# Loops over a register written out step by step, on three engines of a four-layer graph network

## The chip, the cores and the metric

One core of a Trainium2 chip runs the whole program. The metric is device time in microseconds (us) of one execution; three runs are taken and their median is compared. The engines are PE (TensorE, matrix products), ACT (ScalarE), DVE (VectorE), POOL (GpSimd) and SP (SyncE); each has its own instruction stream, and they meet only through semaphores.

## The reference, cut to what matters

Four graph layers follow each other on 100,000 nodes of 64 features with 25,000 edges (sorted by destination), each with a residual sum and a layer norm behind it:

```python
x = _layernorm(x + L0(x, edge_attr_16, src, dst, ...))   # edge attention: softmax over the edges of a node
x = _layernorm(x + L1(x, src, dst, ...))                 # three mean-aggregation layers, each norm + relu + residual
x = _layernorm(x + L2(x, edge_attr_4, src, dst, ...))    # two rounds of messages, each through a GRU cell
x = _layernorm(x + L3(x, edge_attr_32, src, dst, ...))   # two-layer message net, mean over a node's edges
```

Only nodes that are the destination of an edge get anything from their neighbours. For every other node the four layers are a chain of small dense products of its own row.

## The kernel before, in words

Work is cut into tiles of 1,024 rows, held as 128 partitions x 512 columns (two halves of 64 features). There are 25 edge tiles (`TE`) and 98 node tiles. The kernel runs nine phases one after the other: `src` (the dense chain for the source node of each edge), `d0` (attention), `d1` to `d3` (the three mean layers), `d4` and `d5` (the two GRU rounds), `d6a` (messages of the last layer) and `d6b` (their means, scattered to the output). In all phases but the last, batches of two node tiles, which take no part in the graph, run interleaved with the edge tiles and fill their waiting time.

A phase is a sequence of steps. `STEP` says what a step holds: in `src` and `d0` four edge tiles and two node batches; in `d1` to `d6a` eight edge tiles and one node batch; in `d6b` four edge tiles. The function `take_turns` writes one step for one engine: it merges the rounds of the edge pairs and of the node batches in a fixed order. Each engine (PE, ACT, DVE) calls `each_step`, which places the steps: an optional first step written out by itself (`peel`, L356), a hardware loop over the steps in between (`eng.Fori`, L358), and a last step with the single left-over edge tile (L360). `src` and `d0` have six full steps, `d1` to `d6a` three, `d6b` six. PE peels the first step in `src`; DVE peels in `d6a` and `d6b`; ACT peels nowhere.

Inside the loop `t` is a register of the engine. Every wait whose count depends on the step is an expression of it, so the engine computes a value and then waits for it, as in L385 and L411:

```python
eng.wait_ge(S[k], t * turns[ph, k] + (base[ph, k] + ...))
eng.wait_ge(loaded[b], t * (4 * LOADS[ph]) + (before(LOADS, ph, b) + 16 * LOADS[ph]))
```

Helpers that hold these waits: `wait` (L378, for nodes L382, for edges L385), `wait_before` (L396), `wait_loaded` (L411), `wait_stored` (L419, L421) and the scans (L1178). A loop's own register work and its branch are booked on L358.

The code that stands at a step's edge: at the end of a step the node stream does its last norm (`row_norm`: ACT L792 and L797, DVE L1057, L1066 and L1074). At the start of a step in `src`, PE has turned the gathered rows (L499), ACT copies them from PSUM (L824, first the two edge tiles into X from PA, then the two node tiles into X from PB), and PE's first product is `PA<-X,centre` (L522) of the node tiles. In `d0` ACT copies XS (L858), and DVE's first work is the four comparisons that make SAME (L1204, L1205), then the node norm (L1050), the attention's slopes (L1215 to L1221), and the node layer (L1098, L1103, L1109). ACT loads a table of functions by hand (L752) where a stage needs another; at the start of each step `fresh` (L852) forgets which one is loaded. A further load appears in the trace on L824, which the program did not write.

POOL issues the indirect gathers (L1717), the index lookups and the final scatter (L1789) in loops of its own, and SP all other transfers, also in loops; neither uses `each_step`.

Of the kernel before, what the change touches and what calls it, by code (L numbers as in the profile page):

```python
# [42 lines left out]
def build(nc, a, out):  # L43
# [3 lines left out]
    TE = -(-E // TILE)  # L47
# [101 lines left out]
    with ExitStack() as ctx:  # L149
# [167 lines left out]
        def take_turns(ph, t, edge_rounds, node_rounds, fresh, last=False):  # L317

            fours, batches = STEP[ph]
            pairs = [(t, range(0, 1))] if last else [(t + i * B, bs) for i in range(fours)
                                                     for bs in (range(0, 2), range(2, B))]
            if last:
                batches = last_batches(ph)
            fresh()

            edges_of = [iter(edge_rounds(at, bs)) for at, bs in pairs]
            nodes_of = [iter(node_rounds((t, j))) for j in range(batches)]

            n_edge, n_node = (ROUNDS[ph] - 1) * len(pairs) + 1, (ROUNDS["nodes"] - 1) * batches + bool(batches)

            stretch = n_edge if last else n_node
            order = sorted([((i + 0.5) / n_edge, 0, i) for i in range(n_edge)]
                           + [((i + 0.6) / stretch, 1, i) for i in range(n_node)])
            if ph in BEHIND and not last:

                order = [x for i in range(n_edge)
                         for x in [(0, 0, i)] + [(0, 1, None)] * (i % (ROUNDS[ph] - 1) in BEHIND[ph])]
                assert sum(nodes for _, nodes, _ in order) == n_node  # L340
                places = iter(range(n_node))
                order = [(0, nodes, next(places) if nodes else i) for _, nodes, i in order]
            for _, nodes, i in order:
                streams, rounds = (nodes_of, ROUNDS["nodes"]) if nodes else (edges_of, ROUNDS[ph])
                k, joint = i // (rounds - 1), i % (rounds - 1) == 0
                if joint and k > 0:
                    next(streams[k - 1])
                if k < len(streams):
                    next(streams[k])
            for stream in edges_of + nodes_of:  # L350
                assert next(stream, "over") == "over"

        def each_step(eng, ph, edge_rounds, node_rounds=None, peel=False, fresh=lambda: None):

            size = STEP[ph][0] * B
            if peel:  # L356
                take_turns(ph, 0, edge_rounds, node_rounds, fresh)
            with eng.Fori(size if peel else 0, TE - size, size) as t:  # L358
                take_turns(ph, t, edge_rounds, node_rounds, fresh)
            take_turns(ph, TE - 1, edge_rounds, node_rounds, fresh, last=True)  # L360

# [93 lines left out]
        def _(pe):  # L455
# [148 lines left out]
            def nodes_of(ph):  # L604
                return lambda t: chain(NODES[ph], t, range(B, B + M), "any", False)

            each_step(pe, "src", lambda t, bs: chain("src", t, bs, "any", True), nodes_of("src"), peel=True)

            level = {"d0": 1, "d4": 5, "d5": 6}
# [22 lines left out]
            def d0(t, bs):  # L632
# [13 lines left out]
                yield  # L646
            phase_over("src", 6)
            each_step(pe, "d0", d0, nodes_of("d0"))

            def turn_src(ph, t, bs):  # L650
# [5 lines left out]
            def sage_phase(ph, i):  # L656
                def rounds(t, bs):
                    turn_src(ph, t, bs)
                    yield
                    sage_layer(ph, t, bs, i, [], True)  # L660
                    yield
                    if i == 2:
                        norm_of(ph, t, bs, 4, [(wc["wfc"], Y), (centre[:, :], X)], ["added2"])
                        yield
                        turn_out(ph, t, bs, X, "edge", 4, "normed4")
                    else:
                        turn_out(ph, t, bs, Y, "edge", 2 + i, f"added{i}")
                    yield
                each_step(pe, ph, rounds, nodes_of(ph))
# [1155 lines left out]
```

## Time and profile before

| | |
|---|---|
| time, median of 3 runs | 4864.11 us (4863.36 to 4866.91) |
| profiled execution: time, span | 4868.64 us, 4866.8 us |
| PE busy, share of the span | 3884.0 us, 80% |
| DVE, ACT, POOL busy | 3098.3 us (64%), 2709.4 us (56%), 2523.6 us (52%) |
| mean granted TensorE clock | 0.923 of full speed |
| instructions in the trace | 54053 |

Busy time counts only work of the engine itself. Register arithmetic, branches and waiting are no busy time; they show as idle time ahead of the next instruction, with the name of what ended it. "issue" there means that nothing the profile shows ended the wait.

### The profile page before, as it was taken

The page shows a single profiled execution, that of the slowest core. Times are in us where ns is not written, and L with a number is a line of the kernel's source. Part 1 is how long each engine was busy: PE and PEld are TensorE (multiplying, and loading weights), DVE is VectorE, ACT ScalarE, POOL GpSimd, SP SyncE. Part 2 cuts the span into 40 slices and gives each one's busy share as a digit, 9 for nine tenths or more (in the row PEclk, how much of TensorE's full clock was granted, in tenths as well). Part 3 has the DMA queues.
Part 4 walks back from the last instruction along what each step waited for, and adds up shares of the span by engine and source line. Part 5 has one row for each costly group of instructions (what it writes and reads, how often), then busy time and mean ns, then how long its engine had stood idle before and what let it go on. Part 6 is the DMA issues. An engine that isn't in the chain of part 4 may idle for free.

```text
span 4866.8 us, 54053 instructions
## 1 busy us (share of the span) xinstructions
PE 3884.0 (80%) x11439; PEld 1820.8 (37%) x11439; DVE 3098.3 (64%) x4476; ACT 2709.4 (56%) x4050; POOL 2523.6 (52%) x2768
## 2 busy tenths in 40 slices
PE   4989999898778878776888879988887888788531
PEld 2444444443333333332433334433333333344431
DVE  3766766776777777774767767766665666554431
ACT  2766666666576665663545555655555565555210
POOL 5344243334777776405747756635533443277376
PEclk9999999999999989998999999999998999999765
DMA  4211111112322323116965635523432433243430
GB/s 60 51 59 50 52 61 48 59 48 43 76 71 71 82 56 80 51 61 100 147 132 132 165 96 162 173 80 100 106 98 79 125 98 100 63 119 102 134 119 32
DMA packets 615180, 430.81 MB, mean 89 GB/s; under 512 B 428656, under 2 KB 431898, under 8 KB 614968
## 3 DMA queue, kind: packets, MB, share of 16 engines
q1 hardware_dynamic: 462473, 360.80, 24.9%
q0 software_dynamic: 76800, 64.99, 8.4%
q10 hardware_dynamic: 75714, 3.14, 1.6%
q14 instruction: 156, 1.27, 0.1%
q8 instruction: 37, 0.61, 0.1%
HBM read 252.30 MB, written 180.01 MB: 89 GB/s over the span
## 4 chain that ended last, share of the span: by engine, by line
PE 25%; issue 10%; POOL 9%; ACT 7%; DVE 6%; DMA 0%; POOLq 0%; DVEq 0%; ACTq 0%; SPq 0%
PE PA L522 10%; PE PB L513 6%; POOL rows L1717 6%; POOL out L1789 3%; PE PB L522 2%; ACT Z L769 1%; ACT R L769 1%; PE PA L554 1%; PE PA L546 1%; PE PA L492 1%; ACT R L760 1%; DVE AG L1179 1%; PE PA L499 1%; ACT L752 1%; ACT R L762 1%
## 5 line engine op out<-in xcount | busy, mean ns | idle before, releaser
L1717 POOL DMA_INDIRECT rows<-table,gi x1000 | 984.3, 984 | 383.0 <-issue 281.3
L513 PE MATMUL PB<-R,mean_block 128*128 128x512 f32 x1726 | 912.7, 645 | 159.2 <-ACT R L760 144.6
L762 ACT ACTIVATE R<-PB,eps 128x512 f32<-128x512 f32 x863 | 593.1, 687 | 348.6 <-PE PB L513 348.1
L1717 POOL DMA_INDIRECT rows<-in_x,gi x600 | 605.3, 1009 | 212.7 <-issue 170.7
L513 PEld LDWEIGHTS PB<-R,mean_block 128*128 128x128 f32 x1726 | 293.5, 198 | 755.0 <-issue 579.4
L522 PE MATMUL PA<-Y,wcentred 128*128 128x512 f32 x888 | 470.4, 633 | 86.4 <-DVE Y L1109 86.4
L760 ACT ACTIVATE R<-PA,bcent 128x512 f32<-128x512 f32 x569 | 381.9, 687 | 273.5 <-PE PA L522 265.5
L1119 DVE SCALAR_TENSOR_TENSOR R<-PA,bias,R 128x512 f32<-128x512 f32 x296 | 220.1, 750 | 469.5 <-PE PB L557 237.3
L1050 DVE SCALAR_TENSOR_TENSOR X<-PA,bcent,R 128x512 f32<-128x512 f32 x321 | 239.4, 750 | 414.7 <-ACT R L762 405.3
L522 PE MATMUL PA<-X,centre 128*128 128x512 f32 x592 | 325.2, 651 | 106.1 <-ACT X L824 105.9
L760 ACT ACTIVATE R<-PA,node_bcent 128x512 f32<-128x512 f32 x294 | 199.8, 687 | 375.1 <-PE PA L522 374.8
L1669 POOL COPY gi<-src_slot 128x8 int32 (+1 forms) x125 | 42.3, 338 | 673.1 <-PE PA L499 233.0
L784 ACT ACTIVATE R<-R,bias 128x512 f32<-128x512 f32 x296 | 212.6, 722 | 203.6 <-DVE R L1119 135.9
L492 PE MATMUL PA<-wcentred,X 128*128 128x128 f32 x984 | 166.1, 310 | 171.5 <-DVE AG L1382 167.8
L752 ACT ACT_TABLE_LOAD x234 | 300.2, 1283 | 4.2
L522 PEld LDWEIGHTS PA<-Y,wcentred 128*128 128x128 f32 x888 | 167.6, 200 | 295.0 <-issue 232.2
L522 PE MATMUL PB<-X,wraw 128*128 128x512 f32 x542 | 265.2, 609 | 6.4 <-ACT R L762 2.1
L1789 POOL DMA_INDIRECT out<-rows_o,gv x200 | 207.2, 1036 | 106.3 <-issue 55.0
L1776 POOL DMA_INDIRECT rows<-table,gi x200 | 206.5, 1033 | 76.7 <-issue 55.8
L1695 POOL DMA_INDIRECT gv<-node_slot,mi x200 | 207.5, 1037 | 74.3 <-issue 54.4
L1687 POOL DMA_INDIRECT node_slot<-gv,mi x200 | 205.7, 1028 | 76.2 <-issue 54.0
L792 ACT ACTIVATE R<-Z 128x512 f32<-128x512 f32 x123 | 77.1, 631 | 295.2 <-DVE Z L1057 294.3
(274 smaller groups left out, 7568.7 us busy)
## 6 DMA issues: line engine op xcount, KB each, us to landing
SAME<-same_d SPq DMA_DIRECT2D x175, 256.5 KB
table<-rows_o SPq DMA_DIRECT2D x150, 256.0 KB
table<-rows_o SPq DMA_DIRECT2D x300, 128.0 KB
X<-state SPq DMA_DIRECT2D x150, 256.0 KB
DEG<-inv_degree_d SPq DMA_DIRECT2D x100, 256.0 KB
rows<-in_x SPq DMA_DIRECT2D x98, 256.0 KB, 3.9
out<-rows_o SPq DMA_DIRECT2D x98, 256.0 KB, 2.7
state<-X SPq DMA_DIRECT2D x75, 256.0 KB
```

Of the source, the lines that this page charges most:

```text
L492: last = mm(bank[b][:, q * P:(q + 1) * P], tokens, w, start=(k == 0), stop=(k == len(pairs) - 1))
L513: mm(PB[b][:, :], mean_block[:, :], R[b][:, :], start=True, stop=True)\
L522: last = mm(bank[b][:, :], w, st[b][:, :], start=(k == 0), stop=(k == len(pairs) - 1))
L752: nc.scalar.preload_act_table_set(which)
L760: lambda b: fn(R[b][:, :], PA[b][:, :], ACT.Square, bias=centre_bias(ph, l)))
L762: lambda b: fn(R[b][:, :], PB[b][:, :], ACT.Abs_reciprocal_sqrt, bias=eps[:, :]))
L784: lambda b: fn(R[b][:, :], R[b][:, :], ACT.Tanh, bias=bcol[f"ih_n{r}"]))
L1050: v.scalar_tensor_tensor(dst[b][:, :], PA[b][:, :], centre_bias(ph, l), R[b][:, :], ALU.add, ALU.mult)\
L1119: v.scalar_tensor_tensor(R[b][:, :], PA[b][:, :], bcol[f"hh_n{r}"], R[b][:, :], ALU.add, ALU.mult)\
L1695: g.indirect_dma_start(gv[b][:, k:k + 1], None, node_slot, column_of(mi[b], k))\
L1717: g.indirect_dma_start(to[b][:, c * D:c * D + D], None, from_, column_of(gi[b], 8 * k + j))\
L1789: g.indirect_dma_start(out, column_of(gv[b], j), rows_o[b][:, c * D:c * D + D], None, bounds_check=N - 1, oob_is_err=False).then_inc(scatt ...
```

## The change

In `each_step` the hardware loop is replaced by a loop of the program that writes the kernel. `t` is then a plain number, every step of every phase stands in the instruction stream by itself, and all waits have constant values. The end of the range is written differently; both run the same steps. POOL's and SP's loops stay.

```diff
             size = STEP[ph][0] * B
             if peel:
                 take_turns(ph, 0, edge_rounds, node_rounds, fresh)
-            with eng.Fori(size if peel else 0, TE - size, size) as t:
+            for t in range(size if peel else 0, TE - 1, size):
                 take_turns(ph, t, edge_rounds, node_rounds, fresh)
             take_turns(ph, TE - 1, edge_rounds, node_rounds, fresh, last=True)
```

## Rows read from the trace of the kernel before

**Rows 1.** PE's waits over the whole span: total us, times, longest.

```profile
PE PA L522 <- ACT X L824: 105.9, 44, 7.9
PE PA L522 <- DVE Y L1109: 86.4, 47, 5.4
```

**Rows 2.** The chain that ended last within d1, by line.

```profile
by line: POOL rows L1717 59.4%; issue 29.9%; DMA rows<-table,gi 3.8%; POOL gi L1669 2.4%; PE PA L492 0.8%; DVE rows_o L1074 0.5%; POOLq L1669 0.5%; PE PA L499 0.4%; PE PA L522 0.3%; DVE X L1050 0.3%; POOLq L405 0.3%; DVE Z L1057 0.3%; ACT R
```

**Rows 3.** DVE's waits: unexplained ones in d0, and for the scatter in d6b.

```profile
DVE rows_o L1074 <- DMA out<-rows_o,gv: 93.6, 19, 10.1
...
DVE SAME L1204 <- issue: 32.6, 5, 7.1
```

**Rows 4.** ACT's waits that nothing in the profile ended: total us, times, longest.

```profile
ACT L824 <- issue: 13.0, 5, 2.8
...
ACT R L760 <- issue: 3.6, 1, 3.6
```

**Rows 5.** Line L824, its table loads: count, duration min/median/max, first and last start.

```profile
L824 ACT ACT_TABLE_LOAD  x6: 1283/1283/1283, 77.2 to 966.1; - x6
```

**Rows 6.** ACT in order of time at a looped step edge of src.

```profile
430.33 0.30 ACT L797 ACTIVATE V<-V,eps 128x8 f32<-128x8 f32 x1 [0.30 <-DVE V L1066]
433.13 1.28 ACT L824 ACT_TABLE_LOAD   x1 [2.50 <-issue]
434.43 1.08 ACT L824 ACTIVATE X<-PA 128x512 f32<-128x512 f32 x2
```

**Rows 7.** ACT in order of time where src's loop is left.

```profile
1140.35 0.30 ACT L797 ACTIVATE V<-V,eps 128x8 f32<-128x8 f32 x1 [0.30 <-DVE V L1066]
1140.56 0.58 ACT L824 ACTIVATE X<-PA 128x512 f32<-128x512 f32 x1
```

**Rows 8.** PE's first product behind each of these two edges.

```profile
436.15 3.75 PE L522 MATMUL PA<-X,centre 128*128 128x512 f32 x4 [7.63 <-ACT X L824]
...
1141.77 3.75 PE L522 MATMUL PA<-X,centre 128*128 128x512 f32 x4 [3.67 <-ACT X L824]
```

**Rows 9.** Stretches of lowered clock: length, PE busy, clock, DMA share, GB/s.

```profile
430.80:441.04 10.24, 4.89 (x6) 0.50 0.46 130
1140.78:1147.60 6.82, 5.83 (x7) 0.50 0.57 176
```

**Rows 10.** DVE in order of time at a looped step edge of d0.

```profile
1542.04 0.69 DVE L1204 TENSOR_TENSOR SAME<-IDS 64x513 f32<-64x513 int32 x1 [7.14 <-issue]
```

**Rows 11.** PE behind node layer 0 in d0's first step and in a looped one.

```profile
1254.11 1.10 PE L522 MATMUL PA<-Y,wcentred 128*128 128x512 f32 x2 [2.01 <-DVE Y L1109]
...
1562.36 1.10 PE L522 MATMUL PA<-Y,wcentred 128*128 128x512 f32 x2 [3.39 <-DVE Y L1109]
```

**Rows 12.** ACT in order of time at the same edge of d0.

```profile
1533.78 0.30 ACT L797 ACTIVATE V<-V,eps 128x8 f32<-128x8 f32 x1 [0.60 <-DVE V L1066]
1534.19 1.09 ACT L858 ACTIVATE XS<-PA 128x512 f32<-128x512 f32 x2
```

**Rows 13.** Register arithmetic of the edge and node waits: count, duration, first and last start.

```profile
L382 DVEq ALU_OP  x894: 40/40/52, 87.8 to 4527.2; - x179
L382 PEldq ALU_OP  x851: 32/32/42, 259.1 to 4525.2; - x171
L382 ACTq ALU_OP  x672: 35/35/42, 82.3 to 4522.3; - x168
...
L385 DVEq ALU_OP  x804: 40/40/40, 91.3 to 4785.7; - x161
L385 PEldq ALU_OP  x757: 32/32/36, 263.8 to 4785.0; - x190
L385 ACTq ALU_OP  x591: 35/35/44, 80.6 to 4790.6; - x197
```

**Rows 14.** DMA queues of instructions: packets, MB, share of 16 engines.

```profile
q14 instruction: 156, 1.27, 0.1%
q8 instruction: 37, 0.61, 0.1%
```

## The prediction

> **What bounds the kernel now.** I read the waits of PE first, because PE is the busiest engine (80% of the span). The reader is to see that PE is kept waiting mostly by ACT's copies into X and by DVE's node layers, not by transfers [rows 1]. Then I asked which phases PE does not set. Within d1 the chain of work that ended last runs through POOL's gathers for 59% [rows 2], and in d6b DVE waits for the scatter, 93.6 us in 19 waits [rows 3]. d1 and d6b, and d2, which does the same gathers as d1, therefore follow POOL, whose loops are not touched; I count nothing there. src, d0, d3, d4, d5 and d6a follow PE, ACT and DVE.
>
> Next came the waits that nothing in the profile ended, since register work and branches are no busy time. On DVE there is one large entry: SAME, 32.6 us in 5 waits [rows 3]. On ACT there are two: L824, 13.0 us in 5 waits, and one single wait of 3.6 us on L760 that I can't place [rows 4]. Five is the number of times that a loop of six steps jumps back. L824 is the first work of a step in src on ACT, SAME that of a step in d0 on DVE. So the two phases with the longest bodies pay at each jump; ACT's jumps in d0 and all jumps of the later phases leave no such entry. I take the idle time to be the code of the body being brought in again behind the jump. The table loads on L824, six of 1.283 us, stand in src alone [rows 5].
>
> **src: the jump and the table load.** At a looped edge ACT starts its last small norm at 430.33, idles 2.50 us, loads a table, and makes the first copy at 434.43 [rows 6]. Where the loop is left and the last step follows in straight code, the same norm starts at 1140.35 and the copy at 1140.56, with no table load between them [rows 7]. That is 4.10 us against 0.21 us: 3.89 us for one edge, in one and the same trace. PE feels all of it: its first product waits for these copies, with a gap of 7.63 us at the looped edge and 3.67 us at the exit [rows 8]. Written out, every edge is like the exit. The table load goes too, as the exit shows: after straight code the table is known, only the very first step keeps its load. Sum over five edges: 13.0 us of jump and 5 x 1.283 = 6.4 us of loads, 19.4 us.
>
> A part is given back by the clock. PE's granted clock is at its lower level (1.2 GHz) behind both edges. At the looped edge PE works 4.89 us in that stretch, at the exit 5.83 us [rows 9]: with the shorter gap PE resumes earlier and does more at half speed. At half speed half of it is lost, so 0.5 x (5.83 - 4.89) = 0.5 us an edge, 2.4 us for five. Net for src: 17.0 us (bounds 7, reasoned below, and 19.4). DVE's own jump in src costs nothing before or after: its first work of the step waits for ACT and PE several microseconds later.
>
> **d0: DVE's jump.** DVE stands for 7.14 us before SAME [rows 10]. ACT and PE go on meanwhile, and DVE then works without a pause through the slopes and node layer 0, which PE waits for: 3.39 us in this step. The first step of d0 comes in without a jump, and there PE waits 2.01 us at the same place [rows 11]. So a jump costs PE 1.38 us at this place, 6.9 us for five. But DVE also waits for PE and ACT further on in the step, where a lead can run out. Bounds 0 and 6.9 us; I take 4, a little above the middle, since the stretch right behind is still set by DVE.
>
> The Trainium skill ("Runtime: NRT & Kernel Launch", Instruction fetch mechanics) says that a taken branch to code outside the two blocks an engine holds forces a fetch of the target block before execution goes on. The trace agrees that such a stall exists; by one fetch of 2.50 us, as ACT's, DVE would stand for 2.5 us, its lead would be gone before PE needs it, and the total gain would be 23.6 us instead of 27.6. The row has 7.14 us, more than one, and the row decides.
>
> **Edges of the other loops.** ACT at an edge of d0: 0.41 us from the start of the small norm to the next copy [rows 12], against 0.21 us in straight code [rows 7]: 0.20 us for the register step, the branch and the restart. On the path in d0 (5) and in d3, d4, d5 and d6a (2 each): 13 x 0.20 = 2.6 us (bounds 0 and 2.6).
>
> **Register arithmetic.** The two lines that hold most waits account for 1698 operations of 40 ns on DVE, 1608 of 32 ns on PE and 1263 of 35 ns on ACT [rows 13]: 67.9 + 51.5 + 44.2 = 163.6 us if each were on the path, which is the upper bound; below it is 0. Nearly all run while the engine executes the instruction before, which hides them (a full tile on DVE takes 0.69 us [rows 10]). If that cover is gone, one costs its 32 to 40 ns once more, with the wait it feeds. They matter where an engine has run dry and a second wait follows the first. Such gaps hardly show: beside the entries named above ACT and DVE list almost no idle time without a cause [rows 3, 4]. The truth is near the lower bound; I take 4 us, about 100 operations on the path at 35 to 40 ns. No wait, transfer or queue is added or moved; SP's and POOL's order stays.
>
> **The sum.** 17.0 + 4.0 + 2.6 + 4.0 = 27.6 us. The profiled execution took 4868.6 us, 1.8 us more than its span and 4.5 us more than the median of the runs; it becomes 4841.0, and the median 4864.1 - 27.6 = 4836.5 us.
>
> **Rivals.**
> Slower: straight code has to be brought in too. PE's stream is then about three times as long: src holds two of its six full steps now, d0 and d6b one or two of six, the rest one of three. If the 37 larger packets [rows 14] are PE's, some 75 come on top. If PE stood at each crossing as ACT does at a jump, 2.5 us, that is 190 us: 5027 us. It decides from 27.6 / 75 = 0.37 us a crossing. Against it: the same trace holds much straight code (the peeled step, all first passes, all last steps), and idle time without a cause sits at the jumps, but for one 3.6 us [rows 4]. For it: on PE a written-out src and d0 were never run.
 By the first statement this rival's price is near nothing; no run here shows it for all of PE's code.
>
> The jump's cost stays: ACT's next step isn't there yet when it is reached in straight code either. Then only the loads (6.4 us), the edges (2.6) and the arithmetic (4.0) are won: 13.0 us, 4851 us. The exit edge speaks against it [rows 7].
>
> Given back: PE runs slow through the whole 3.89 us gained at an edge, losing 1.95 us of each, and d0, the other edges and the arithmetic give nothing: 19.4 - 9.7 = 9.7 us at the best, and about 7 us with the 2.4 of above: 4857 us, no difference that can be told. For it: the exit's lower clock did last long after PE resumed [rows 9]; against it: not that long.
>
> More is won: a quarter of the register arithmetic is on the path, 41 us instead of 4: a gain of 64.5 us, 4800 us. For it: chains from engine to engine are tight in d3 to d6a; against it: the missing idle time.
>
> **How the numbers follow.** About 0.2%, 9.7 us, is what can be told from no change here: under 4854.4 us is faster, over 4873.8 us slower. Forecast 0.66 (its own range 4816 to 4852, from a gain of 12 to 48 us: src at 10 with little else, or all upper bounds and some 20 us of arithmetic), more won 0.12, the jump's cost stays 0.06, given back 0.10, slower 0.06. Faster: 0.66 + 0.12 + 0.06 = 0.84; same 0.10; slower 0.06. The range 4810 to 4856 takes in the forecast, the jump that stays, most of what is given back and the near side of more won; it leaves out about 0.18.
>
> **What the profile after would show.** Right: no entry of L824 or SAME without a cause; one table load on L824 instead of six; PE's gap at each edge of src about 3.7 us instead of 7.6; no branches of L358; PE's wait for Y in d0 shorter by a microsecond a step; d1, d2 and d6b as long as before. src should be shorter by some 17 us, d0 by 4 to 8, all the rest together by a few. The prediction is wrong if PE, ACT or DVE show idle time without a cause spread over the straight code, if src's edges keep a gap over 5 us, or if steps of d3 to d6a shorten by more than 1 us each.

## The result and the profile after

The changed kernel takes 4851.32 us (median of 7 runs, 4846.5 to 4856.89), the kernel before, on the same chip, 4865.44 us (7 runs). The ratio is 0.9971, 95% interval 0.9961 to 0.9981: 14.1 us less. 27.6 us less were forecast. The time lies in the forecast range and on its side, but half of the gain is missing. The profiled execution took 4856.89 us, with a span of 4855.1 us.

First the stages, each from the first node row product of one phase to that of the next (lengths in us, from the windows of the two traces):

| | start | src | d0 | d1 | d2 | d3 | d4 | d5 | d6a | d6b |
|---|---|---|---|---|---|---|---|---|---|---|
| before | 163.3 | 971.5 | 1081.0 | 374.5 | 319.8 | 361.9 | 457.2 | 519.8 | 306.5 | 311.3 |
| after | 166.2 | 951.7 | 1069.9 | 376.7 | 317.7 | 361.6 | 464.6 | 521.6 | 312.9 | 312.2 |

Four of these windows of the kernel before, src, d0, d4 and d6a, and then all behind d0 (columns: stretch, length, TensorE's busy time with its count, its granted clock, DMA share, GB/s):

```profile
163.30:1134.80 971.50, 887.84 (x2634) 0.96 0.17 53
1134.80:2215.80 1081.00, 860.17 (x2276) 0.92 0.26 66
...
3272.00:3729.20 457.20, 377.14 (x1166) 0.96 0.37 98
...
4249.00:4555.50 306.50, 258.96 (x929) 0.96 0.39 108
...
2215.80:4866.80 2651.00, 2045.22 (x6258) 0.91 0.45 113
```

The same windows of the changed kernel:

```profile
166.20:1117.90 951.70, 888.28 (x2635) 0.97 0.18 55
1117.90:2187.80 1069.90, 853.21 (x2276) 0.93 0.27 67
...
3243.80:3708.40 464.60, 382.59 (x1166) 0.94 0.37 96
...
4230.00:4542.90 312.90, 265.88 (x929) 0.95 0.38 105
...
2187.80:4855.10 2667.30, 2069.36 (x6258) 0.90 0.45 112
```

src is 19.8 us shorter, d0 11.1. At the end of d0 the changed kernel is 28.0 us ahead, all that was forecast for the whole kernel. Then 16.3 us are lost: d4 is 7.4 us longer, d6a 6.4, d1 2.2, d5 1.8 (d2 is 2.1 shorter). Over d1 to d6b TensorE's busy time rises from 2045.2 to 2069.4 us, for the same 6258 instructions. So it is not idle time that grew there; the same matmuls ran more often at the lower of TensorE's two clocks, 1.2 GHz. 2.9 us are lost at the start. All of these are single profiles, and phases whose code is the same move by several microseconds from one profile to the next; the experiments show how far.

Now the entries on which the forecast stood. Waits of TensorE in the changed kernel (total, times, longest), which answer to [rows 1]:

```profile
PE PA L522 <- DVE Y L1109: 88.4, 50, 5.4
PE PA L522 <- ACT X L824: 85.8, 44, 3.7
```

The wait for ScalarE's copies is 20.1 us shorter and its longest falls from 7.9 to 3.7 us. The wait for VectorE's node layers has not become shorter.

All waits of ScalarE and VectorE that nothing in the profile ended, which answer to [rows 3, 4]:

```profile
ACT R L760 <- issue: 2.1, 1, 2.1
ACT R L792 <- issue: 1.0, 4, 0.3
ACT R L762 <- issue: 0.5, 3, 0.2
ACT X L824 <- issue: 0.5, 1, 0.5
...
DVE Y L1109 <- issue: 0.4, 1, 0.4
```

The 13.0 us of L824 and the 32.6 us of SAME are gone. TensorE has four such waits in the changed kernel, 6.8 us in all. The two largest, 3.7 us on L499 and 2.2 us on L522, both in d4, end 0.10 us after VectorE's work on their inputs, so they are waits for VectorE that the view does not name.

ScalarE at an edge of src (start, duration, idle time before it), which answers to [rows 6], and TensorE's first product behind it, which answers to [rows 8]:

```profile
427.03 0.30 ACT L797 ACTIVATE V<-V,eps 128x8 f32<-128x8 f32 x1 [0.29 <-DVE V L1066]
427.23 1.07 ACT L824 ACTIVATE X<-PA 128x512 f32<-128x512 f32 x2
...
428.93 2.79 PE L522 MATMUL PA<-X,centre 128*128 128x512 f32 x4 [3.72 <-ACT X L824]
```

0.20 us from the last small norm to the first copy instead of 4.10, and a gap of 3.72 us instead of 7.63: each edge is like the exit [rows 7, 8].

The one table load that is left on L824 is at the start. ScalarE there, in the changed kernel:

```profile
81.85 1.28 ACT L824 ACT_TABLE_LOAD   x1 [81.85 <-PE PA L499]
83.14 1.09 ACT L824 ACTIVATE X<-PA 128x512 f32<-128x512 f32 x2
```

and in the kernel before:

```profile
77.23 1.28 ACT L824 ACT_TABLE_LOAD   x1 [77.23 <-DVE edges L1020]
80.55 0.60 ACT L824 ACTIVATE X<-PA 128x512 f32<-128x512 f32 x1 [2.03 <-PE PA L499]
```

With the loop the first load ran while ScalarE still waited for TensorE. Written out, it stands behind that wait, on the path. That is 1.28 of the 2.9 us; the wait itself also ended 1.3 us later in this profile (81.85 against 80.55 us). The start took 162.0 to 163.8 us in the eight profiles with ScalarE's loop in src and 162.7 to 166.2 us in the ten with the load behind the wait.

VectorE's first work in a step of d0, and TensorE's first two waits for Y in that step, which answer to [rows 10, 11]:

```profile
1513.96 0.68 DVE L1204 TENSOR_TENSOR SAME<-IDS 64x513 f32<-64x513 int32 x1
...
1539.53 1.10 PE L522 MATMUL PA<-Y,wcentred 128*128 128x512 f32 x2 [1.94 <-DVE Y L1109]
...
1548.00 1.22 PE L522 MATMUL PA<-Y,wcentred 128*128 128x512 f32 x1 [3.89 <-DVE Y L1109]
```

The second wait of the same step in the kernel before:

```profile
1570.83 2.08 PE L522 MATMUL PA<-Y,wcentred 128*128 128x512 f32 x2 [2.51 <-DVE Y L1109]
```

The jump is gone and the first wait falls from 3.39 to 1.94 us. The next one, a node layer later, grows from 2.51 to 3.89. Together they are 5.83 us, against 5.90 before: in this step nearly nothing is left of the jump.

The instruction queue that grew, which answers to [rows 14] (with TensorE alone written out it carries 96 packets too, with ScalarE and VectorE alone 37, so it is TensorE's):

```profile
q8 instruction: 96, 1.57, 0.1%
```

### The profile page after: what moved, and what is told of

Same layout as the page of the kernel before. It is cut to its first block, busy times and chain, and to the rows that moved or that the text cites. A ratio compares the mean times of both kernels' runs of the same rounds, so it can differ in the third digit from the quotient of the medians.

```text
span 4855.1 us, 48457 instructions
## 1 busy us (share of the span) xinstructions
PE 3904.0 (80%) x11439; PEld 1830.3 (38%) x11439; DVE 3095.4 (64%) x4476; ACT 2699.0 (56%) x4045; POOL 2524.1 (52%) x2768
## 4 chain that ended last, share of the span: by engine, by line
PE 28%; issue 8%; POOL 8%; ACT 7%; DVE 6%; DMA 1%; POOLq 0%; DVEq 0%; SPq 0%; ACTq 0%
PE PA L522 11%; PE PB L513 6%; POOL rows L1717 5%; POOL out L1789 3%; PE PB L522 3%; ACT Z L769 1%; ACT R L769 1%; PE PA L554 1%; PE PA L492 1%; ACT L752 1%; PE PA L546 1%; PE PA L499 1%; ACT R L760 1%; DVE AG L1179 1%; DVE EF L1179 1%
## 5 line engine op out<-in xcount | busy, mean ns | idle before, releaser
L522 PE MATMUL PA<-Y,wcentred 128*128 128x512 f32 x888 | 477.6, 642 | 88.4 <-DVE Y L1109 88.4
L522 PE MATMUL PA<-X,centre 128*128 128x512 f32 x592 | 326.9, 654 | 85.8 <-ACT X L824 85.8
L522 PEld LDWEIGHTS PA<-Y,wcentred 128*128 128x128 f32 x888 | 169.3, 203 | 296.9 <-issue 230.3
L522 PE MATMUL PB<-X,wraw 128*128 128x512 f32 x542 | 264.7, 608 | 5.9 <-ACT R L762 1.9
```

What stands on the lines that cost most here:

```text
L522: last = mm(bank[b][:, :], w, st[b][:, :], start=(k == 0), stop=(k == len(pairs) - 1))
```

## The experiments

Two theories at first. A: the loss in d1 to d6a is TensorE's clock, which falls at gaps that were there before; where it falls depends on when the gaps come, not on how the code is written. B: the steps written out cost time of their own in the later phases. Theories C and D came up on the way.

Most kernels differ from the kernel before in one place, by a condition (a phase, an engine) that chooses the form of the steps; only the condition is given below:

```diff
-            with eng.Fori(size if peel else 0, TE - size, size) as t:
-                take_turns(ph, t, edge_rounds, node_rounds, fresh)
+            if CONDITION:
+                for t in range(size if peel else 0, TE - 1, size):
+                    take_turns(ph, t, edge_rounds, node_rounds, fresh)
+            else:
+                with eng.Fori(size if peel else 0, TE - size, size) as t:
+                    take_turns(ph, t, edge_rounds, node_rounds, fresh)
```

Every ratio is to the kernel before on the same chip, with its 95% interval.

**The change once more.** No edit.

> The changed kernel once more, unchanged, for how far its times and its clock spread. Theory A (src and d0 win about 28 us; the 16 us lost afterwards are PE's granted clock falling more often in d1, d4, d5 and d6a at gaps that are not longer than before, which comes out differently from one execution to the next): ratio near 0.997 again, but the low-clock time of d4, d5 and d6a in this profile differs from that of the first profile (51, 55 and 34 us there) by ten microseconds or more, and the step lengths of d4 with it. Theory B (the steps written out cost time of their own in the later phases): the same phases take the same time in this profile as in the first, within 2 us each.

Ratio 0.9975 [0.9966, 0.9984], 12.1 us less (11 runs, 4837.3 to 4864.6; the kernel before spread over 4860.2 to 4869.5). d4 took 464.5 us again, d1 373.8 instead of 376.7, d6a 309.2 instead of 312.9. So d4 repeats, as B said, and other phases don't; A misses too, since the time at the lower clock in d4 and d5 differs by about 3 us and not by ten; the times of this kernel spread over three times as many microseconds as those of the kernel before on this chip.

**Only src and d0.** CONDITION is `ph in ("src", "d0")`.

> Only src and d0 are written out, on all three engines; d1 to d6b keep their loops. Theory B (written-out steps of d1 to d6b cost some 13 us of their own): the whole 28 us of src and d0 less 3 us at the start stay, ratio 0.9945 to 0.995 (about 4840 us). Theory A (the loss there is PE's clock, which follows when PE's gaps come and not whether the steps are written out): the gain is the same as with all phases written out, 10 to 20 us, ratio 0.996 to 0.998, with d4 to d6a longer than in the kernel before although their code is the same.

0.9954 [0.9940, 0.9967], 23.9 us less; d4 457.7 us. Writing out less wins more. A in its first form (a gain of 10 to 20 us here too) falls.

**Only d1 to d6b.** CONDITION is `ph not in ("src", "d0")`.

> Only d1 to d6b are written out; src and d0 keep their loops. Theory B: slower by about 13 us, ratio 1.0027, with the loss in d4 and d6a. Theory A: within 5 us of the kernel before (ratio 0.999 to 1.001): the loops of these phases cost next to nothing, and writing them out neither. My forecast on record counted 1.6 us of loop edges here and part of 4 us of register arithmetic: a gain of 2 to 4 us.

1.0015 [1.0006, 1.0024], 7.4 us more; d4 461.2 us, d6a 313.3. The rest of the loops, which I had priced as a gain, cost time when written out.

**ScalarE in src alone.** CONDITION is `ph == "src" and eng.engine == nc.scalar.engine`.

> Only ScalarE's steps of src are written out; every other loop stays, TensorE's and VectorE's in src too. If the gain of src is ScalarE's jump and its table load alone, src is shorter by 18 to 20 us as with everything written out (951.7 against 971.5 us), and the time before src's first product is 3 us longer, since the table load then stands behind the first wait: a net 14 to 17 us at the end of src. If TensorE's or VectorE's jumps had a part in it, src is shorter by less than 15 us. What is left at the end depends on the later phases: 5 to 17 us, ratio 0.9965 to 0.999.

0.9957 [0.9944, 0.9971], 23.6 us less: one engine in one phase wins as much as src and d0 on three. src took 945.6 us, 25.9 less than with its loop where 18 to 20 were expected, and 6.1 less than with all engines written out there; the start 166.0 us.

**The same with the loads put back.** As the last, and

```diff
-            each_step(act, "src", lambda t, bs: chain("src", t, bs, True), nodes_of("src"), fresh=fresh)
+            each_step(act, "src", lambda t, bs: chain("src", t, bs, True), nodes_of("src"),
+                      fresh=lambda: (nc.scalar.preload_act_table_set(RSQRT), fresh()))
```

> ScalarE's steps of src alone are written out, and each of them begins with a table load set by hand, where the loop had its own: the jump is gone and the loads are back. If my split of the edge (2.60 us of jump and 1.283 us of load, one after the other on the path) holds, src takes 5 x 1.283 = 6.4 us more than with ScalarE's steps alone written out (945.6 us), about 952 us, and the start is back at 163.3 us, since the first load is again ahead of the first wait. Rival: the load is hidden behind TensorE once the jump is gone; src stays at 946 us. Over all: ratio 0.9962 to 0.9975.

ScalarE and TensorE at an edge of src in this kernel:

```profile
425.56 0.30 ACT L797 ACTIVATE V<-V,eps 128x8 f32<-128x8 f32 x1 [0.30 <-DVE V L1066]
425.87 1.28 ACT L855 ACT_TABLE_LOAD   x1
427.17 1.08 ACT L824 ACTIVATE X<-PA 128x512 f32<-128x512 f32 x2
...
428.89 3.59 PE L522 MATMUL PA<-X,centre 128*128 128x512 f32 x4 [5.15 <-ACT X L824]
```

TensorE's gap is 1.43 us longer than without the load (3.72): the load is on the path, as forecast, and the jump makes up the rest of the 7.63. src takes 954.8 us, 9.2 more than without the loads, of which 6.4 are the loads' own time; the start is back at 161.6. The whole kernel shows none of it: 0.9955 [0.9942, 0.9969].

**VectorE in d0 alone.** CONDITION is `ph == "d0" and eng.engine == nc.vector.engine`.

> Only VectorE's steps of d0 are written out: its jump of 7.1 us in front of SAME goes, five times. On record I took 4 us for it (bounds 0 and 6.9). If that holds, d0 takes 1074 to 1077 us instead of 1081 and the ratio is 0.9985 to 0.9995; rival: the lead is lost further on in the step, or in the clock, d0 stays within 1.5 us of 1081 and the ratio within 0.001 of 1.

d0 took 1077.1 us, 4.0 less than before, the size forecast, but this decides nothing: in the nine profiles that keep all of d0's loops it took 1073.3 to 1081.0 us (1076.7 with ScalarE's src alone written out). TensorE's idle time in d0 is the lowest of all here, 215 us against 220 to 227 with all loops, and its busy time the highest, 862 us. The ratio is 0.9993 [0.9984, 1.0002]. The first wait for Y in the edge's step is 1.92 us here and the second 3.89, as in the changed kernel.

**ScalarE in src, one table load ahead of it.** As for ScalarE alone, and

```diff
-            each_step(act, "src", lambda t, bs: chain("src", t, bs, True), nodes_of("src"), fresh=fresh)
+            need_tables(RSQRT)
+            each_step(act, "src", lambda t, bs: chain("src", t, bs, True), nodes_of("src"), fresh=lambda: None)
```

> ScalarE's steps of src alone are written out, and the table they all share is loaded once by hand ahead of the first wait: the load behind the first wait goes (2.7 us at the start: 166.0 back to 163.3 us), and so does the second one, which each of the seven steps has behind its first copies (L752, 1.283 us) if it is on the path there. Theory: src falls from 945.6 us by 0 to 9 us; the copy into X, TensorE's product of X and the load run beside each other, so I expect 2 to 4 of it. Ratio 0.9940 to 0.9957; rival: what is gained comes back through the clock and the ratio stays at 0.9957 or above.

0.9934 [0.9921, 0.9948], 32.2 us less (4833.4 us): better than both kernels. The start is back at 163.5 us; src takes 942.5 us. ScalarE at the start in this kernel:

```profile
77.98 1.28 ACT L752 ACT_TABLE_LOAD   x1 [77.98 <-DVE edges L1020]
81.45 0.60 ACT L824 ACTIVATE X<-PA 128x512 f32<-128x512 f32 x1 [2.19 <-PE PA L499]
```

The load is again under the wait. Against ScalarE alone 8.6 us more are won in the runs (on another chip); 5.6 us of them lie at the start and in src in the profiles, the rest in phases whose code is the same.

**More work at the start of d4.** The changed kernel, and in the first step of d4, ahead of the product of the messages:

```diff
+                    for b in bs if ph == "d4" and isinstance(t, int) and t == 0 and bs == range(0, 2) else ():
+                        wait(pe, ph, "times_degree", t, b)
+                        for _ in range(3):
+                            mm(PA[b][:, :], wat[f"msg_s{r}"], AG[b][:, :], start=True, stop=True)
```

> The changed kernel, everything written out, with six products more on TensorE (1.3 us at full clock) in the first step of d4 alone, ahead of the product of the messages; their result is overwritten. Theory A (d4 is longer by 7 us because TensorE's gap of 2.87 us in its first step comes 1.4 us earlier against the changes of the granted clock: it then falls at 32.8 us from d4's first mark, and does not in the kernel with loops): the work added brings the gap back to where the loops have it, the fall at 32.8 us goes, and d4 takes 455 to 461 us instead of 464.6, shorter with more work. Theory B (the written-out steps are slower by themselves): d4 takes 464.6 + 1.3 = 466 us, with the same low-clock stretches.

A miss for both: d4 took 471.5 us, 6.9 more for 1.3 us of work. The clock no longer fell at 32.8 us from d4's first mark, but at 39.7. 0.9980 [0.9971, 0.9989].

**TensorE held at the start of d4.** The changed kernel, and

```diff
             pe.wait_ge(ones_set, 1)
+            for _ in range(5): pe.wait_ge(ones_set, 1)
             gru_phase("d4", 0)
```

> Everything written out, and TensorE held at the start of d4 by five more waits for a count that is already reached, about 0.4 us: with loops it began d4 0.36 us later behind the same memset of VectorE (gap of 4.20 us against 3.87), since the loop's registers are set there. Theory A, now with a place: the 0.36 us that the change saves there let the granted clock rise sooner (3.4 us of low clock at the start of d4 against 6.8), TensorE then reaches its gap of 2.87 us 1.4 us earlier, and the clock falls behind that gap in every step. Held back, d4 is again as with loops: gap 4.2 to 4.3 us, 6.8 us of low clock at the start, steps of about 127.2 and 126 us, d4 457 to 459 us instead of 464.6. Theory B (written-out steps are slower by themselves): d4 stays at 464 to 465 us.

TensorE's first work of d4 here:

```profile
3243.24 1.94 PE L499 MATMUL PA<-ident,rows 128*128 128x128 f32 x8 [4.07 <-DVE edges L1349]
```

and the window of d4:

```profile
3236.90:3694.20 457.30, 375.46 (x1167) 0.97 0.37 98
```

The gap is 4.07 us; counted in the same way it is 4.03 with loops and 3.70 in the changed kernel. The clock at the start and the length are as A forecast: with waits added and nothing taken away, d4 is 7.3 us shorter than in the changed kernel and as long as with loops. 0.9959 [0.9943, 0.9975], 24.7 us less. This is one profile, of the fastest of six runs that lie between 4832.7 and 4853.7 us.

**TensorE in d4 alone.** CONDITION is `ph == "d4" and eng.engine == nc.tensor.engine`.

> The kernel before, with TensorE's steps of d4 alone written out. Theory A: the gap at the start of d4 is 3.9 us instead of 4.2, the low clock there lasts 3.4 us instead of 6.8, and d4 takes 461 to 466 us instead of 457.2, so that this kernel is slower than the one before by 4 to 8 us (ratio 1.0008 to 1.0016) although all it does is to leave out register work. Theory B, that the loss comes from ScalarE's or VectorE's code: d4 stays at 457 us and the ratio within 0.0005 of 1.

The gap is 3.70 us and the low clock at the start is the short one, as forecast, but d4 takes 457.4 us and the ratio is 1.0000 [0.9991, 1.0009]. So the start of d4 alone doesn't decide.

**d1 to d6b on ScalarE and VectorE.** CONDITION is `ph not in ("src", "d0") and eng.engine != nc.tensor.engine`.

> d1 to d6b written out on ScalarE and VectorE alone; TensorE keeps all its loops. Theory A: TensorE enters d4 as before (gap 4.2 us), d4 stays at 457 to 458 us, and of the 7 us that writing out d1 to d6b on all three engines cost (ratio 1.0015) at least half is gone: ratio 0.9995 to 1.0008. Theory B (ScalarE's or VectorE's written-out code costs it): ratio 1.0015 as with all three, d4 at 461 us or more. For d6a I have no place: 306 us if TensorE's code decides there too, 313 us if not.

1.0020 [1.0011, 1.0029], 9.6 us more; d4 464.5 us with TensorE's loop and gap of 4.03 us. The loss goes with ScalarE's or VectorE's steps, as B placed it.

**TensorE in all phases.** CONDITION is `eng.engine == nc.tensor.engine`.

> TensorE's steps of all phases written out, ScalarE and VectorE keep their loops. The rival of straight code that has to be brought in (2.5 us at each of 75 crossings, 190 us) would show here alone, with idle time without a cause on TensorE spread over all phases. By both theories there is none of it: src stays at 971 us and d0 at 1080 us, since their jumps are ScalarE's and VectorE's. Theory A adds 4 to 8 us in d4, ratio 1.0005 to 1.002; Theory B, which blames the other two engines, nothing: ratio 0.9995 to 1.0005.

0.9989 [0.9980, 0.9999], 6.6 us less, neither theory's number; src 971.6, d0 1080.9, d4 457.4 us. TensorE's only wait without a cause in this kernel:

```profile
PE PA L499 <- issue: 3.7, 1, 3.7
```

It is the gap at the start of d4, behind VectorE's memset. There is no idle time at crossings.

**Other holds at the start of d4,** four kernels. Theory C: written-out steps of d4 cost 7 us, and only a hold that copies the loop's own entry takes it back. One or thirteen more waits in the changed kernel, six or thirteen in the kernel before:

```diff
             pe.wait_ge(ones_set, 1)
+            for _ in range(1): pe.wait_ge(ones_set, 1)
```

> Everything written out, TensorE held at the start of d4 by one more satisfied wait, about 0.1 us (gap of about 3.8 us in front of the first turn of d4, 3.70 without it and 4.07 with five). Theory A (a few tenths of a microsecond decide where TensorE's gaps fall against the changes of the clock, for written-out steps and loops alike): the low clock at the start of d4 lasts 3.4 us as without the hold, and d4 lies anywhere between 456 and 467 us. Theory C (written-out steps of d4 cost 7 us, and only the very hold that copies the loop's own entry takes it back): d4 at 464 to 465 us.

> The same with thirteen more waits, about 0.8 us: gap of 4.4 to 4.6 us. Theory A: the low clock at the start of d4 lasts 6.8 us, as with every gap of 4.0 us or more so far, and d4 lies between 455 and 467 us whatever the hold adds by itself. Theory C: 464.6 + 0.8 = 465.4 us.

> The kernel before, all loops, with six more satisfied waits of TensorE at the start of d4, about 0.3 us: gap 4.3 us instead of 4.03. Theory A: loops are as sensitive: d4 changes by more than the hold itself in one direction or the other in at least one of the two kernels of this kind. Theory C: d4 at 457.2 + 0.3 = 457.5 us.

> The kernel before with thirteen more satisfied waits of TensorE at the start of d4, about 0.8 us: gap 4.8 us. Theory A: see the run with six; d4 between 452 and 466 us. Theory C: d4 at 457.2 + 0.8 = 458.0 us.

Written out, d4 took 464.0 us with one (gap 3.81) and 464.4 us with thirteen (gap 4.52), C's numbers within 1 us. With loops it took 460.7 with six (gap 4.38) and 461.0 with thirteen (gap 4.70), 3.5 us more than in the kernel before, as A allowed. But d4 with all its loops and no hold took 457.2 to 457.7 us in four profiles and 460.8 in two (VectorE's d0 alone written out; ScalarE's src with one load ahead), so the holds need not be the cause. Ratios: 0.9956 [0.9939, 0.9972], 0.9962 [0.9949, 0.9976], 1.0008 [0.9998, 1.0018], 1.0009 [0.9999, 1.0018]. The written-out form sits at the long end.

**The place, D.** Theory D: the loss comes from one edge, where ScalarE is sooner, TensorE's next wait longer, and the clock falls behind that wait. In the second and third step of d4 ScalarE's written-out form goes with one difference at the edge: TensorE's gap in front of the first product is 0.71 or 0.72 us in the eight profiles with ScalarE's steps written out and nothing added to them, and 0.99 to 1.32 us in the eleven with ScalarE's loop. TensorE in the third step of d4 with loops, from the first product on:

```profile
3533.56 1.95 PE L522 MATMUL PA<-X,centre 128*128 128x512 f32 x4 [1.02 <-ACT X L824]
3536.05 1.96 PE L513 MATMUL PB<-R,mean_block 128*128 128x512 f32 x4 [0.53 <-ACT R L760]
3539.78 1.12 PE L522 MATMUL PA<-AG,wraw 128*128 128x512 f32 x2 [1.78 <-DVE EF L1179]
3540.74 1.02 PE L522 MATMUL PA<-W,wraw 128*128 128x512 f32 x2
```

In the changed kernel:

```profile
3508.62 1.96 PE L522 MATMUL PA<-X,centre 128*128 128x512 f32 x4 [0.71 <-ACT X L824]
3511.11 1.96 PE L513 MATMUL PB<-R,mean_block 128*128 128x512 f32 x4 [0.53 <-ACT R L760]
3515.25 1.75 PE L522 MATMUL PA<-AG,wraw 128*128 128x512 f32 x2 [2.19 <-issue]
3516.80 1.91 PE L522 MATMUL PA<-W,wraw 128*128 128x512 f32 x2
```

ScalarE is 0.31 us sooner, TensorE waits 0.41 us longer for VectorE's scans at the next place, and behind that wait a pair of matmuls takes 1.91 us instead of 1.02: the clock has fallen. (The row names no cause for the 2.19 us; VectorE's second scan into EF ends at 3515.15, 0.10 us ahead of the product.) Giving the 0.3 us back, in two ways. First the changed kernel with a small copy of ScalarE at the start of each step of d4 (`spare` is a tile of its own):

```diff
-                each_step(act, ph, rounds, nodes_of(ph), fresh=fresh)
+                each_step(act, ph, rounds, nodes_of(ph), fresh=lambda: (
+                    fresh(), r == 0 and fn(spare[:, :], bcent[:, 0:8], ACT.Copy)))
```

> Everything written out, and ScalarE makes one small copy (128x8 into a tile nobody reads, about 0.30 us) at the start of each step of d4. Theory D: written out, ScalarE's copies into X come 0.30 us sooner at each edge of d4 (TensorE's gap in front of them 0.88 us against 1.18 with loops), TensorE then waits 0.41 us longer for VectorE's scans in front of the messages (2.35 against 1.95 us), and behind that longer gap the granted clock falls at 12 to 13 us of the step, which none of the kernels with ScalarE's loop shows. The small copy gives the 0.30 us back: gaps of about 1.2 and 1.95 us, no fall at 12 to 13 us in any step, d4 at 457 to 461 us instead of 464.6, with an instruction more. Theory C (the written-out form costs it): d4 at 464.6 us or more.

The copy gave only part of it back, and the clock fell as before. TensorE in the third step:

```profile
3509.51 1.96 PE L523 MATMUL PA<-X,centre 128*128 128x512 f32 x4 [0.94 <-ACT X L825]
...
3515.92 1.76 PE L523 MATMUL PA<-AG,wraw 128*128 128x512 f32 x2 [1.97 <-issue]
```

and the window of d4:

```profile
3243.70:3708.40 464.70, 382.59 (x1167) 0.94 0.37 96
```

d4 stays at 464.7 us, 0.9970 [0.9959, 0.9980]. It is no test of the gaps of 1.0 and 1.8 us, which it didn't reach.

Second, ScalarE's loop in d4 itself. CONDITION is `not (ph == "d4" and eng.engine == nc.scalar.engine)`.

> Everything written out but ScalarE's steps of d4, which keep their loop. Theory D: the gaps at the edges of d4 are 1.18 and 1.95 us, the clock does not fall at 12 to 13 us of any step, d4 takes 457 to 461 us (457.4 where TensorE alone was written out) instead of 464.6. Theory C, with the cost in VectorE's or TensorE's written-out steps: 464 to 465 us.

TensorE in the third step of d4:

```profile
3505.59 1.95 PE L522 MATMUL PA<-X,centre 128*128 128x512 f32 x4 [1.02 <-ACT X L824]
...
3511.92 1.10 PE L522 MATMUL PA<-AG,wraw 128*128 128x512 f32 x2 [1.88 <-DVE EF L1179]
3512.85 1.02 PE L522 MATMUL PA<-W,wraw 128*128 128x512 f32 x2
```

and the windows of d4 and of all behind d0:

```profile
3240.50:3701.40 460.90, 380.04 (x1167) 0.95 0.37 97
...
2191.30:4834.10 2642.80, 2047.71 (x6258) 0.91 0.45 113
```

The gaps of the loop are back, the pair takes 1.02 us, the third step 126.1 us instead of 128.5, d4 460.9 instead of 464.6. The second step still took 128.5, from falls at other gaps. All behind d0 takes 2642.8 us instead of 2667.3, and the kernel 0.9947 [0.9933, 0.9960], 27.7 us less: with ScalarE's loop in d4 kept, the change is worth what was forecast for it. The runs tell it from the kernel with ScalarE's copy on the same chip (4833.4 to 4844.5 us against 4845.3 to 4857.1). But the place explains little of it: of the 24.5 us behind d0 only 3.7 lie in d4; 10.5 lie in d6a, 7.1 in d1 and 2.2 in d5, whose code is that of the changed kernel.

And the longer wait is not enough to make a step longer. With five waits at the start of d4 TensorE's edges have the same gaps, and the clock falls behind the second one (granted 0.51 of full speed from 3505.2 to 3508.6 us). The wait, then the third step whole and what is left of it behind that fall:

```profile
3503.92 1.10 PE L522 MATMUL PA<-AG,wraw 128*128 128x512 f32 x2 [2.19 <-DVE EF L1180]
...
3491.90:3618.10 126.20, 105.85 (x345) 0.99 0.36 97
3508.60:3618.10 109.50, 92.59 (x290) 1.00 0.30 78
```

The same two stretches in the changed kernel:

```profile
3503.20:3631.70 128.50, 108.72 (x346) 0.96 0.35 95
3518.90:3631.70 112.80, 96.46 (x292) 0.97 0.29 76
```

The step with the five waits takes 126.2 us, as with loops, since the clock does not fall again in it. In the changed kernel it falls twice more. What decides on these later falls was not found.

The stretch behind d0 in the profiles of all kernels, with ScalarE's steps of d4 in the form named (lowest to highest):

| ScalarE's steps of d4 | profiles | behind d0 | d4 |
|---|---|---|---|
| loop, other engines' forms various | 11 | 2642.8 to 2654.1 us | 457.2 to 461.0 us |
| written out, with the hold of five waits | 1 | 2646.8 us | 457.3 us |
| written out, the other eight | 8 | 2657.1 to 2667.3 us | 461.2 to 471.5 us |

The table does not single out ScalarE's d4: in ten of the eleven kernels of its first row ScalarE and VectorE keep their loops in all of d1 to d6b, and in all nine others both are written out there. Only the last kernel parts the two.

## Why the prediction missed

**The step that failed: the edges of the other loops (2.6 us) and the register arithmetic (4.0 us) were counted as gains behind d0, and TensorE's clock there at nothing.** The forecast put ScalarE's 0.20 us at an edge on the path in d0 and d3 to d6a. Behind d0 these terms were 1.6 us and part of the 4.0; writing out d1 to d6b alone measured a loss of 7.4 us (1.0006 to 1.0024). In d4 the edge is saved, 0.31 us, but it isn't on the path: the next wait, for VectorE's scans, takes it back in full (0.41 us; the two gaps are 2.80 us with loops and 2.90 written out). Of the register arithmetic nothing shows: TensorE's idle time behind d0 is 594.9 to 600.8 us in all profiles but that of the kernel before (605.8), and 598 us on average in either form. What grew is its busy time, 2045.2 to 2069.4 us: the clock. In d4 a step of 126.0 us takes 128.5, with a fall of the clock behind the longer wait and two more later. That the longer wait is the cause of the loss is not shown, since the step with five waits has it and takes 126.2. I had a clock term and the rival "given back", but priced both from src's edges alone, where the gap gets shorter; in d4 one gap gets shorter and the next longer.

**src, 17.0 us:** right in size, with one cost left out. TensorE's idle time in src falls by 20.2 us, where jumps and loads were forecast at 19.4, and it is 63 to 64 us in every profile with ScalarE's src written out and no load put back. The phase got 19.8 us shorter, but the start 2.9 us longer, which I had not counted: I wrote that the very first step keeps its load and did not ask where in that step it now stands (1.28 us of the 2.9). The split of the edge into jump and load holds: the load put back alone lengthens TensorE's gap by 1.43 us. The gap forecast, 3.7 us, is 3.72.

**The clock in src, 2.4 us given back:** the sign depended on the rest. With all engines written out TensorE's busy time in src is 888 to 893 us, against 887 to 889 with loops; with ScalarE's steps alone it falls to 882.3 and src takes 945.6 us, against 951.6 to 955.9 with all three engines in nine profiles. TensorE's and VectorE's steps there, which I counted at nothing, cost 6 us or more in the profiles.

**d0, 4.0 us:** not shown. At the place named the first wait falls by 1.45 us and the next one takes back 1.38; that the lead can run out I had allowed for. VectorE alone can't be told from the spread of d0. With all engines written out d0 takes 1066.3 to 1070.0 us in nine profiles, which is more than was forecast. In the changed kernel 7.0 of the 11.1 us are TensorE's busy time at the same work, which is the clock; but 853 us of busy time came with d0's loops too, with ScalarE's src alone written out. Which engine's steps win it was not tried. The total at the end of d0, 28.0 us, met the 27.6 forecast for the whole kernel by chance.

**The rival of straight code that has to be brought in** did not come. q8 carried 59 packets more, where 75 were estimated, and TensorE written out in all phases shows no idle time at any crossing. The Trainium skill ("Runtime: NRT & Kernel Launch", Instruction fetch mechanics) says that crossing into the next block is mostly hidden; the traces agree, with one wait of 3.7 us without a cause on TensorE in 4862 us, and that one stands behind a memset. **The jump's cost stays** and **more won** fell with [rows 4]'s entries gone and no phase from d3 to d6a shorter by a microsecond. d1, d2 and d6b were as long as before within 2.2 us, as forecast.

**What stays open.** Why the clock falls more often behind d0 when ScalarE's and VectorE's steps are written out, and how much of the 16.3 us is ScalarE's edge in d4 and how much chance: the kernels with one and thirteen waits were 22.4 and 18.6 us faster than the kernel before in their runs although their d4 stayed at 464 us, more than the changed kernel's 12 to 14 (which was not run on that chip), and no kernel was made that changes ScalarE's d4 alone from the kernel before. d6a's 6 us have no place: its long form (313 us) came with loops too (312.9 us with ScalarE's src alone written out).

## What to carry to other kernels

Write out the loop whose jump shows as idle time without a cause, on that engine, if the next wait of the engine that sets the pace does not take the gain back, and leave the others: here one engine in one phase won 23.6 us, everything 12 to 14. VectorE's jump in d0 showed 32.6 us of such time, and writing it out alone won nothing that the runs can tell. A few tenths saved at an edge are worth what the next wait leaves of them; follow them to that wait, and look at whether TensorE's clock falls behind it. When code leaves a loop, look at where automatic table loads land: one load moved ahead of the first wait, with the repeated ones left out, won another 5.6 us at the start and in src.

## What the hardware showed unexpectedly

Twenty profiles gave d4 lengths from 457.2 to 471.5 us for nearly the same work, and all but one lie within 0.5 us of 457.4, 461 or 464.5 us. Code that was not touched does it too: d4 with all its loops took 457.2 or 460.8 us. With five waits for a count already reached, 0.4 us in all, the written-out form took 457.3 instead of 464.6, with one wait 464.0 and with thirteen 464.4. So a few microseconds in one phase of one profile are no evidence here for what an edit did; TensorE's idle time was steadier than the length (63 to 64 us in src, where the length was 942.5 to 955.9).

The full program in straight code spread more from run to run: 4837.3 to 4864.6 us in 11 runs, against 4860.2 to 4869.5 in 21 of the kernel with loops on the same chip. On other chips the kernel with loops spread over up to 16.8 us.
